# First transform of a graph layer: where epsilon and the scale's 1 are added

## The diff under test

The epsilon is no longer added by an instruction of VectorE: GpSimd writes it once into a tile, and ScalarE's square root reads the variance and adds the epsilon as its bias. VectorE's reciprocal is written into `scale` directly, and `shift` and `factor` read it there. The 1 is added to `scale` by one instruction over all 392 columns, after the last group. Two waits are new: VectorE's means wait for the square root of two groups before (`rooted`, which now reads the variance), and the square root waits for the reciprocal of two groups before (`inverted`).

```diff
@@ -555,15 +555,15 @@
         out = sb("out", [P, RING, SLOTS, D])
         stats = sb("stats", [P, 2, SLOTS, 6])
         mean_var = sb("mean_var", [P, 2, SLOTS, 2])
-        var, root, inverse = (sb(n, [P, 2, SLOTS]) for n in ("var", "root", "inverse"))
+        root, eps = sb("root", [P, 2, SLOTS]), sb("eps", [P, 1])
         factor = sb("factor", [P, RING, SLOTS])
         turned = ps("turned", [P, 4, 2, KD, P])
         product = ps("product", [P, 4, 2, D])
         w_in, w_split = sem("w_in"), sem("w_split")
         rows_in = [sem(f"rows_in{b}_") for b in range(RING)]
         stored = [sem(f"stored{b}_") for b in range(RING)]
-        stats_ok, mean_ok, var_ok, cent_ok, scale_ok = (
-            sem(n) for n in ("stats_ok", "mean_ok", "var_ok", "cent_ok", "scale_ok"))
+        stats_ok, mean_ok, cent_ok, shift_ok, eps_ok = (
+            sem(n) for n in ("stats_ok", "mean_ok", "cent_ok", "shift_ok", "eps_ok"))
         rooted, inverted, factor_ok, window_ok = (
             sem(n) for n in ("rooted", "inverted", "factor_ok", "window_ok"))
         turned_ok, hi_ok, lo_ok, product_ok, out_ok = (
@@ -617,30 +617,25 @@
             def means(it, b):
                 g, c = RING * it + b, b % 2
                 wait(dve, cent_ok, SLOTS * (g - 1))
+                wait(dve, rooted, g - 1)
                 dve.wait_ge(stats_ok, SLOTS * (g + 1))
                 carry(dve, m.dve_passed)
                 for j in range(SLOTS):
                     dve.bn_aggr(mean_var[:, c, j, :], stats[:, c, j, :]).then_inc(mean_ok, 1)
 
-            def variances(it, b):
-                g, c = RING * it + b, b % 2
-                dve.wait_ge(mean_ok, SLOTS * (g + 1))
-                dve.tensor_scalar(var[:, c, :], mean_var[:, c, :, 1], LN_EPS, None, ALU.add).then_inc(var_ok, 1)
-
             def invert(it, b):
                 g, c = RING * it + b, b % 2
                 dve.wait_ge(rooted, g + 1)
-                dve.reciprocal(inverse[:, c, :], root[:, c, :]).then_inc(inverted, 1)
-
-            def keep_scale(it, b):
-                g, c = RING * it + b, b % 2
+                dve.reciprocal(m.scale[:, bass.ds(g * SLOTS, SLOTS)], root[:, c, :]).then_inc(inverted, 1)
+
+            def make_factor(it, b):
+                g = RING * it + b
                 cols = bass.ds(g * SLOTS, SLOTS)
                 dve.wait_ge(inverted, g + 1)
-                dve.tensor_scalar(m.scale[:, cols], inverse[:, c, :], 1.0, None, ALU.add).then_inc(scale_ok, 1)
-                dve.scalar_tensor_tensor(m.shift[:, cols], mean_var[:, c, :, 0], -1.0, inverse[:, c, :],
-                                         ALU.mult, ALU.mult).then_inc(scale_ok, 1)
+                dve.scalar_tensor_tensor(m.shift[:, cols], mean_var[:, b % 2, :, 0], -1.0, m.scale[:, cols],
+                                         ALU.mult, ALU.mult).then_inc(shift_ok, 1)
                 wait(dve, out_ok, 2 * (g - 3))
-                dve.tensor_tensor(factor[:, b, :], inverse[:, c, :], m.dinv[:, cols], ALU.mult
+                dve.tensor_tensor(factor[:, b, :], m.scale[:, cols], m.dinv[:, cols], ALU.mult
                                   ).then_inc(factor_ok, 1)
 
             def group(it, b):
@@ -655,17 +650,18 @@
                 if far is not None:
                     means(*far)
                 if later is not None:
-                    keep_scale(*later)
-                if far is not None:
-                    variances(*far)
+                    make_factor(*later)
 
             for b in range(2):
-                for stage in (statistics, means, variances):
+                for stage in (statistics, means):
                     stage(0, b)
             invert(0, 0)
-            keep_scale(0, 0)
+            make_factor(0, 0)
             rest_of(0, 0, 0)
             loop(dve, m, group)
+            dve.wait_ge(factor_ok, m.ng)
+            dve.wait_ge(shift_ok, m.ng)
+            dve.tensor_scalar(m.scale[:, :], m.scale[:, :], 1.0, None, ALU.add).then_inc(shift_ok, 1)
 
         @block.gpsimd
         def _(pool):
@@ -689,13 +685,17 @@
                                        mean_var[:, c, j, 0:1].to_broadcast([P, D]), ALU.subtract
                                        ).then_inc(cent_ok, 1)
                 windows(it, b)
+            pool.memset(eps[:, :], LN_EPS).then_inc(eps_ok, 1)
             loop(pool, m, group)
 
         @block.scalar
         def _(act):
             def deviations(it, b):
-                act.wait_ge(var_ok, RING * it + b + 1)
-                act.activation(root[:, b % 2, :], var[:, b % 2, :], ACT.Sqrt).then_inc(rooted, 1)
+                g = RING * it + b
+                act.wait_ge(mean_ok, SLOTS * (g + 1))
+                wait(act, inverted, g - 1)
+                act.activation(root[:, b % 2, :], mean_var[:, b % 2, :, 1], ACT.Sqrt,
+                               bias=eps[:, :]).then_inc(rooted, 1)
 
             def copy_turned(it, b, h):
                 u, k = 2 * (RING * it + b) + h, place(b, h)
@@ -725,6 +725,7 @@
                     copy_turned(*later, 1)
                 scale_product(it, b, 0)
 
+            act.wait_ge(eps_ok, 1)
             deviations(0, 0)
             for h in range(2):
                 copy_turned(0, 0, h)
```

## The computation

```
def _layernorm(x, axis=-1, eps=1e-05):
    m = jnp.mean(x, axis=axis, keepdims=True)
    v = jnp.var(x, axis=axis, keepdims=True)
    return (x - m) / jnp.sqrt(v + eps)
...
    def gcn_conv(h, W, b):
        m = (h @ W)[src] * norm[:, None]
        return jax.ops.segment_sum(m, dst, num_segments=n) + b
    x1 = gcn_conv(x, W1, b1)
...
    return x2 + x
...
x = x + _L0_gnn_ref(_layernorm(x, axis=-1), ...)
```

## Baseline

| what | us |
|---|---|
| median of 3 runs | 3911.0 (3909.0 to 3913.46) |
| time of the profiled execution | 3918.12 |
| its span | 3916.5 |
| the span's part in which the transform's rows are loaded and used | about 101 to 504 |
| TensorE busy over the span | 3724.4 (95%) |
| VectorE busy | 3313.8 (85%) |
| ScalarE busy | 2233.5 (57%) |
| GpSimd busy | 2394.1 (61%) |

### One profiled run, no edit

One profiled execution on the slowest core, in us unless ns is written; L12 is line 12 of the kernel. 1 busy time (PEld: TensorE's weight loads), 2 busy tenths in 40 slices (PEclk: granted clock), 3 DMA queues, 4 the chain that ended last, 5 costly groups with the idle time before them and its releaser, 6 DMA issues. The chain is left out here.

```text
span 3916.5 us, 101845 instructions
## 1 busy us (share of the span) xinstructions
PE 3724.4 (95%) x21733; PEld 3064.1 (78%) x21734; DVE 3313.8 (85%) x9229; ACT 2233.5 (57%) x7648; POOL 2394.1 (61%) x3169
## 2 busy tenths in 40 slices
PE   3899979999999996999999999999999879999999
PEld 2899968888888884666666666666666579999999
DVE  8999969999999987999999999999999645555555
ACT  0577746666666674666666666666666413333332
POOL 0677767788778766666666666666666323333333
PEclk9999989999999997999999999999999979999999
DMA  1788868888888874444444444444444357777886
GB/s 27 232 263 263 264 205 277 270 279 275 270 275 273 275 240 147 160 164 156 161 155 164 159 161 161 161 161 161 160 161 162 116 192 281 278 278 280 281 280 232
DMA packets 436679, 828.60 MB, mean 212 GB/s; under 512 B 32131, under 2 KB 335491, under 8 KB 411396
## 3 DMA queue, kind: packets, MB, share of 16 engines
q1 hardware_dynamic: 398852, 723.88, 54.5%
q0 software_dynamic: 37632, 102.81, 8.9%
HBM read 465.85 MB, written 360.71 MB: 211 GB/s over the span
## 5 line engine op out<-in xcount | busy, mean ns | idle before, releaser
L1649 PE MATMUL tokens_n<-weights_n,y 128*128 128x512 f32 x1564 | 735.3, 593 | 0.0
L1903 POOL TENSOR_TENSOR o_base<-o_x,b_out 128x256 f32<-128x256 f32 x392 | 276.6, 734 | 497.4 <-DVE o_out L1918 448.7
L1079 PE MATMUL agg_n<-got_n,hot_n 128*128 x2352 | 542.9, 381 | 26.9 <-DMA got_n<-messages,src_now_n 23.1
L1894 ACT ACTIVATE o_hi<-o_turned 128x512 fp32r<-128x512 f32 x392 | 234.4, 598 | 522.5 <-PE o_turned L1882 522.5
L1431 POOL TENSOR_TENSOR weights_n<-expd_n,inv_total_n 128x512 f32<-128x512 f32 x392 | 456.4, 1164 | 117.3 <-DVE inv_total_n L1526 117.3
L1079 PEld LDWEIGHTS agg_n<-got_n,hot_n 128*128 128x128 f32 x2352 | 448.3, 191 | 90.9 <-issue 29.9
L1924 DVE TENSOR_TENSOR o_lo<-o_turned,o_hi 128x512 fp32r<-128x512 f32 x392 | 271.7, 693 | 266.3 <-ACT o_hi L1894 266.3
L1613 PE MATMUL agg_n<-got_hi_n,hot_n 128*128 x1176 | 454.0, 416 | 34.5 <-DVE got_n L1508 34.5
L1392 ACT ACTIVATE expd_n<-logits_n,neg_top_n 128x64 f32<-128x64 f32 x1568 | 463.7, 307 | 0.0
L971 POOL DMA_INDIRECT got_n<-messages,src_now_n x392 | 408.5, 1042 | 85.6 <-issue 56.5
L1414 POOL DMA_INDIRECT got_n<-messages,src_now_n x392 | 404.0, 1031 | 90.5 <-issue 59.3
(11 more groups left out here) (197 smaller groups left out, 10213.0 us busy)
## 6 DMA issues: line engine op xcount, KB each, us to landing
slice_weights<-weights_n SPq DMA_DIRECT2D x98, 1024.0 KB, 4.0
o_weights<-slice_weights SPq DMA_DIRECT2D x98, 1024.0 KB, 6.1
t_rows<-in_x SPq DMA_DIRECT2D x98, 512.0 KB, 4.5
messages<-t_out SPq DMA_DIRECT2D x98, 512.0 KB, 3.2
own_n<-messages SPq DMA_DIRECT2D x98, 512.0 KB, 5.8
base_n<-in_x SPq DMA_DIRECT2D x98, 512.0 KB, 4.7
messages<-out_n SPq DMA_DIRECT2D x98, 512.0 KB, 3.2
z<-base_n SPq DMA_DIRECT2D x98, 512.0 KB, 3.5
```

What stands on the lines that cost most here:

```text
L1079: done = pe.matmul(agg[:, j, :], hot[:, b * SLOTS + j, n, :], got[:, bass.ds(k, 1), :].rearrange("p a d -> p (a d)"), start=n == 0, stop=n ...
L1649: done = pe.matmul(tokens[c][:, :], m.y[0:rows, b % 2, j, c * P:(c + 1) * P], weights[0:rows, b, j, :], start=at == 0, stop=at == last_tile)
```

## Expected

It took VectorE to bound the first transform, with TensorE and DMA close behind: 3.97 us a group falls to 3.78 to 3.80, 0.18 us x 98 groups = 18 us saved, giving 3893 us, range 3881 to 3908.

## On the chip

Run time stayed within half a per cent, up by 0.47%.

The changed kernel takes 3932.47 us (median of 5 runs, 3926.0 to 3937.29), the kernel before 3913.46 us (5 runs, 3909.0 to 3914.57): a ratio of 1.0047 with a 95% interval of 1.0036 to 1.0058. It is slower by about 19 us, outside the forecast range.

A forecast was written before the change was run, and what follows sets the result against it.

The forecast's parts named there:

- The strongest way to the slower side: First transform: loads and stores collide, or VectorE's small instructions meet two centerings and TensorE starts groups 0.1 us later; about 3920 us.
- VectorE gets back about 0.58 us a group: First transform: two VectorE additions go; of four small instructions two are long, of two left one: 0.5 + 0.08 us saved.
- 3.78 to 3.80 us a group, 18 us saved: First transform: a four-tile group falls from 3.97 us, saving 0.18 us in each of 98 groups.
- TensorE's slack and the DMA: First transform: TensorE has about 0.2 us slack in 3.97; the DMA at 278 GB/s would allow 3.77 us a group.
- The square root keeps its length, and the added waits are for work done half a group earlier: First transform: neither ScalarE's square root nor the two new waits was given any added time.
- The wide addition of 1 over all tiles: End of the first transform: the one wide addition runs under the last stores.

## Afterwards

### Why the prediction was wrong

It forecast 3893 us, 18 us saved in the transform; measured were 3932.47 against 3913.46 us. Two things were wrong: the pace of the transform with less work on VectorE, and a later stage, the second convolution, whose time the forecast took to be untouched. Places in VectorE's program are numbers of instructions from its start.

**The main cause of the loss is where VectorE's later code stands.** The change makes VectorE's program 17 instructions shorter ahead of the second convolution. There, once in each of 22 iterations, VectorE now stops for about 0.3 us right between a reciprocal that releases a long GpSimd instruction (1.04 us) and the hot masks, the instruction that marks to which row each edge's message is added. GpSimd starts first, and the hot masks take 1.36 us instead of 0.51. An iteration costs 0.90 us more, and the second convolution takes 1610.1 instead of 1590.3 us: 19.8 us, all of the loss. With 17 instructions added to the changed kernel in a branch that isn't taken, the code stands as before and the kernel takes 3912.23 us (before: 3912.04 us). With 239 added in that branch to the kernel before, which has nothing of the change, it takes 3931.1 us. The forecast's sum had the transform as its only term and put every other stage at nothing without a reason; that step failed by 19.8 us. The strongest way to the slower side that it named (loads and stores that meet, or TensorE starting each group later, 3920 us) didn't happen either, since the transform didn't become slower.

**"VectorE gets back about 0.58 us a group": nearly right.** The forecast took the time for that of two small additions, one long (0.5 us) and one short (0.08). VectorE's busy time fell from 99.75 to 87.50 us in 100, over 25.2 groups, which is 0.49 us a group. Of the two small instructions left behind the means (shift and factor), one is long in the mean (508 ns) and one short (130 ns), as forecast.

**"3.78 to 3.80 us a group, 18 us saved": the step that failed.** The forecast took TensorE's slack and the DMA for the only things behind VectorE. The group stayed at 3.98 us (805 matmuls in 100 us, as before), and the transform took 385.1 instead of 386.7 us, 1.6 us less and not 18. Behind VectorE lay a ring of waits nearly as long as its own work: means, centering, transposes, product, high part and scaled products, square root, reciprocal, statistics, and means again, 8.01 us in two groups. VectorE's saved time turned into waiting for the high part (17.5 us) and for the square root (14.8 us between 200 and 480 us). When VectorE's code was put back in its place and the reciprocal moved behind the means, out of the ring, the group took 3.77 us, the transform 17.0 us less than with the reciprocal early, and the kernel 3894.31 us. So the limits by TensorE and the DMA had been sized well (3.78 to 3.80 us); the instruction order on VectorE kept the kernel from reaching them.

**"The square root keeps its length, and the added waits are for work done half a group earlier": half right.** The square root takes 303 ns, where it took 206 before the change, and it stands in the ring; how much of the ring's 8.01 us its longer time makes up wasn't tested. The idle time that appears belongs to a wait that had been in the kernel all along, that of the reciprocal for the square root: it had cost nothing while VectorE came to it late. The two waits that the change adds show no idle time, and the kernel with the reciprocal later has them too.

**The wide addition of 1 over all tiles** showed no cost: with the code moved back, the kernel with it takes 3912.23 us against 3912.04 before.

### What to carry to other kernels

When a busy engine loses work, follow the waits that start at it once around until they come back to it, with start times, and compare the length of that ring with the engine's own work: if they are near to each other, the saving becomes waiting, and an instruction that waits early in the engine's order (here the reciprocal) is what to move. When a change makes an untouched loop slower or faster, compare one iteration in the two traces for a stop that the profile gives no reason for, and move the code with instructions in a branch that isn't taken; without that test, differences of half a per cent between two programs can't be put down to what they compute. A short instruction that shares something with a long one of another engine should not be close behind the one that releases it: a stop of 0.3 us was enough here to lose the race. Another order of these instructions wasn't tried.

### What the runs showed of the hardware

- Code that is executed no differently ran at another speed by its place. The second convolution's loop, 376 VectorE instructions over 16 tiles in four groups, took 1590.3 to 1590.6 us at place 1450 (three kernels), 1610.1 and 1610.2 at 1433 and 1689, and 1596.3 at 1441. The stop stands in the changed kernel between places 1739 and 1742, and in the kernel with 8 more instructions ahead at 1740 (the means of the 13th tile), which fits a boundary near place 1740 and one near 1996, 256 further, where the kernel before with 239 more has it.
- Not every such boundary costs something. With the loop at 1450, the one near 1740 falls behind a copy of 1.01 us (`src_now_n`, the next group's edge sources) and ahead of a group's first `x_n` (layer norm's input). That `x_n` starts 0.93 us after the copy's start, without idle time, as it does after 0.92 us in the two groups before, where no boundary is: I take it that the stop is hidden behind the copy. By the same step of 256 a boundary stands near 1484, in the same loop. With the loop at 1450 the second tile's `x_n` starts there 0.68 us after the hot masks, with 0.12 us idle; at 1433, 1441 and 1689, where the boundary falls elsewhere in that tile, it starts after 0.48 us. At 1433 and 1689 that boundary is at the reciprocal ahead of hot masks, as in the 13th tile, and these still start 0.11 us after it. In the kernel with 239 more the loop's early boundary is the one near 1740 itself. Why it shows late in the loop and not early stays open.
- At the end of each iteration of that loop VectorE stands still for 2.65 to 3.02 us ahead of its next copy `src_now_n`, in all these kernels.
- The Trainium skill, "Runtime: NRT & Kernel Launch", section "Instruction fetch mechanics", says that instructions are fetched in blocks of 256, that crossing a block's end is mostly hidden, and that a taken branch out of the two blocks at hand stalls until the target is there. The traces agree on the 256 and on a stall at the branch (2.65 to 3.02 us), and differ on the crossing where it falls late in the loop: it costs 0.27 us an iteration there, and 0.90 us where GpSimd gets ahead. That it is the fetching of instructions that stops VectorE wasn't measured by itself; only that the stop goes with the place of the code.
- The square root over four values per partition took 303 ns with its bias from a tile and 206 ns without such a tile.
